# VectorE's share of the low expert weights, subtracted in two bursts

**Profiler page.** The page is one execution under the profiler, slowest core; times in us unless marked ns, Lnnn a source line. Parts: engine busy times, 40 slices in busy tenths (PEclk is TensorE's granted clock), DMA queues, the critical chain, the costliest instruction groups (busy, mean ns, idle before and its releaser), DMA issues.

```text
span 1033.5 us, 19169 instructions
## 1 busy us (share of the span) xinstructions
PE 840.7 (81%) x4512; PEld 701.0 (68%) x4513; DVE 630.6 (61%) x2235; ACT 454.5 (44%) x1066; POOL 590.7 (57%) x554
## 2 busy tenths in 40 slices
PE   7936869855875777777567968999999999999995
PEld 7803445544654566565456856898988989898994
DVE  6444555655665677766577869556566555656553
ACT  4323243464566446545644842343424343343331
POOL 1277777777777777777777002636356353535332
PEclk9967989987888788888878989999999999999998
DMA  7577666555555555555554244544343422222221
GB/s 249 174 247 250 203 190 190 139 175 183 147 136 141 135 150 137 140 147 135 142 150 130 63 141 141 122 91 90 71 102 68 113 36 41 41 39 36 39 41 21
DMA packets 81158, 128.87 MB, mean 125 GB/s; under 512 B 21372, under 2 KB 56705, under 8 KB 80593
## 3 DMA queue, kind: packets, MB, share of 16 engines
q0 software_dynamic: 30720, 69.90, 28.8%
q1 hardware_dynamic: 43161, 51.59, 16.3%
q10 hardware_dynamic: 7200, 6.56, 1.9%
HBM read 106.86 MB, written 17.86 MB: 121 GB/s over the span
## 4 chain that ended last, share of the span: by engine, by line
PE 60%; DVE 14%; DMA 10%; issue 7%; POOL 6%; DVEq 2%; ACT 0%; SPq 0%; POOLq 0%; ACTq 0%
PE bank L1445 20%; PE bank L1382 12%; DMA early<-ztab,early 7%; PE bank L1491 7%; POOL early L837 6%; PE bank L1343 4%; PE bank L1479 3%; PE bank L1498 3%; PE bank L1169 2%; DVE acc L1918 2%; PE bank L1185 2%; PE bank L1251 2%; PE bank L1254 2%; PE bank L1222 1%; DVE early L1861 1%
## 5 line engine op out<-in xcount | busy, mean ns | idle before, releaser
L837 POOL DMA_INDIRECT early<-ztab,early x416 | 397.4, 955 | 167.0 <-issue 125.0
L1445 PE MATMUL bank<-split_w,operands 128*128 x1344 | 247.4, 327 | 2.4 <-issue 1.9
L1382 PE MATMUL bank<-early,W 128*128 128x258 f32 x832 | 228.4, 425 | 6.4 <-DVE W L1895 6.1
L1445 PEld LDWEIGHTS bank<-split_w,operands 128*128 128x128 f32 x1344 | 210.0, 189 | 7.6 <-issue 5.5
L1382 PEld LDWEIGHTS bank<-early,W 128*128 128x128 f32 x832 | 168.2, 212 | 52.7 <-issue 23.9
L884 POOL DMA_INDIRECT xg<-ttab,slot_rows x56 | 58.3, 1040 | 225.6 <-DVE late L2089 153.4
L1058 ACT ACTIVATE W<-early 128x128 f32<-128x128 f32 x208 | 91.0, 484 | 125.3 <-PE bank L1382 122.0
L1343 PE MATMUL bank<-ident,early 128*16 128x128 f32 x104 | 23.6, 372 | 130.3 <-DVE early L1878 130.1
L877 POOL DMA_INDIRECT out_rows<-late,slot_rows x56 | 103.1, 1841 | 36.1 <-issue 15.4
L1343 PEld LDWEIGHTS bank<-ident,early 128*16 128x16 f32 x104 | 10.2, 118 | 141.8 <-DVE early L1878 138.7
L1138 ACT ACTIVATE late<-bank 128x384 f32<-128x384 f32 x56 | 27.3, 488 | 178.9 <-PE bank L1445 173.5
(11 more groups left out here) (243 smaller groups left out, 1412.4 us busy)
## 6 DMA issues: line engine op xcount, KB each, us to landing
W<-in_wt SPq DMA_DIRECT2D x26, 512.0 KB, 4.8
W<-in_experts SPq DMA_DIRECT2D x40, 266.5 KB
early<-ztab,early POOLq DMA_INDIRECT x416, 2.9
W<-in_experts SPq DMA_DIRECT2D x3, 2132.0 KB
early<-in_x SPq DMA_DIRECT2D x26, 128.0 KB, 2.2
early<-ztab SPq DMA_DIRECT2D x25, 128.0 KB
early<-late SPq DMA_DIRECT2D x25, 128.0 KB
out_rows<-early ACTq DMA_DIRECT2D x25, 128.0 KB, 1.8
```

What stands on the lines that cost most here:

```text
L837: nc.gpsimd.indirect_dma_start(out=zg[:, k * KG + c, :], out_offset=None, in_=ztab, in_offset=bass.IndirectOffsetOnAxis(ap=src_here[:, k / ...
L1382: last = mm(ps[2 + k // 2 % 2][:, 0:ZR], prob_hot[:, k % 3, c * P:(c + 1) * P], zg[:, k * KG + c, :], start=(k % 2 == 0 and c == 0), stop= ...
L1445: last = mm(bank[:, 0:n], x[:, (k % 2 * KC + c) * P:(k % 2 * KC + c + 1) * P], split_w[:, bass.ds(at + (part + w + c * H), n)], start=(i = ...
```

**Timings so far.**

- median of three runs: 1036.96 us
- profiled execution, its own time: 1035.33 us
- span of the profile: 1033.5 us
- TensorE busy, share of the span: 840.7 us, 81%
- VectorE busy: 630.6 us, 61%
- ScalarE busy: 454.5 us, 44%
- GpSimd busy: 590.7 us, 57%
- mean granted TensorE clock: 0.918
- chain that ended last: TensorE, VectorE: 60%, 14%

**Task.**

```python
h1 = jnp.einsum('nc,ehc->neh', flat, w1)      # C = 256, H = 682, E = 8
h3 = jnp.einsum('nc,ehc->neh', flat, w3)
h = jax.nn.silu(h1) * h3
y = jnp.einsum('neh,ech->nec', h, w2)
out = jnp.einsum('ne,nec->nc', gates, y)
```

**Patch.** VectorE's subtraction of 2842 columns becomes two of 1421, with the bounds in `BURSTS`. The first comes between the tokens' low part and the second product with SiLU, and holds the two waits; the second stays behind the gated product, without waits, and raises the semaphore that TensorE and the loads wait on. Each burst reads the table and branches for itself.

```diff
+BURSTS = ((0, WE // 3), (WE // 3, 2 * WE // 3))
...
+        def split_lo_part(v, e, part):
+            a, b = BURSTS[part]
+            low = split_w[:, bass.ds((e % 2) * (2 * WE) + (WE + a), b - a)]
+            high = split_w[:, bass.ds((e % 2) * (2 * WE) + a, b - a)]
+            return v.tensor_tensor(low, Wf[:, bass.ds((e % RAW) * WE + a, b - a)], high.bitcast(fp32), ALU.subtract)
...
-            def lo_piece(t, k, r):
+            def lo_burst(t, k, r):
                 if isinstance(t, int) and t < 2:
                     return
-                split_named(dve, split_both, t, lambda e: split_lo(dve, v, e, 0))
+
+                def work(e):
+                    dve.wait_ge(hi_split, 2 * e + 1)
+                    dve.wait_ge(lo_split[0], e)
+                    split_lo_part(v, e, 0)
+                split_named(dve, split_both, t, work)
+
+            def lo_rest(t, k, r):
+                if isinstance(t, int) and t < 2:
+                    return
+                split_named(dve, split_both, t, lambda e: split_lo_part(v, e, 1).then_inc(lo_split[0], 1))
...
-            run(dve, SLOTS, RING, 1, [(2, hidT_low), (1, hid_first), (0, xT_low), (1, hid_second), (2, gated),
-                                      (0, lo_piece)])
+            run(dve, SLOTS, RING, 1, [(2, hidT_low), (1, hid_first), (0, xT_low), (0, lo_burst), (1, hid_second),
+                                      (2, gated), (0, lo_rest)])
```

**After the run.** Change in run time: -0.46%.

| | before | changed |
|---|---|---|
| median time | 1036.92 us (7 runs) | 1031.89 us (7 runs, 1030.71 to 1033.16) |
| ratio | | 0.9954, 95% interval 0.9941 to 0.9968 |
| span of the profile | 1033.5 us | 1028.9 us |
| VectorE busy | 630.6 us | 631.2 us |

The account below looks back on a forecast made before the run. TensorE was taken to set the expert stage's pace. Per expert 1.0 to 1.4 us lost against 1.3 won, plus half to one us for other turns' look-ups, gave no change: 1037.0 us, within 1033.0 to 1041.0.

Parts of the forecast that it names:

- Where the loss was and how large it is: Expert stage, TensorE's turns: a low-weight subtraction costs about 1.3 us, six after the first two experts, some 8 us winnable.
- The second half ends in time: VectorE behind the gated product: second half ends no earlier than the whole did, but its deadline moves back with TensorE.
- the old wait: TensorE's low pass waits for VectorE's delayed low-part subtraction, 3.2 us in six waits; claimed to nearly go.
- The transposes wait about 1.0 us: TensorE's transposes of the second product with SiLU: that product ends near 933.36 us, so they wait about 1.0 us.
- 0.93 us of look-up: VectorE ahead of the first half: the expert's number, branch and waits cost 0.93 us, 5.6 us over six before.
- 1.47 us of slack: Between the second product with SiLU ending at 930.87 us and TensorE transposing its result from 932.34 us.
- The other way to the other side: Look-up at its new place costs 0.3 us, transposes wait 0.4, six turns regain 0.9 us each: about 1031.5; faster 0.20.

**Why the prediction was wrong: a look-up priced at a gap that it has only in one place.**

The forecast was no change, 1037.0 us within 1033.0 to 1041.0; measured were 1031.89 us and a ratio of 0.9954 (0.9941 to 0.9968).

The main cause of the gain is that half of VectorE's subtraction, 1.64 us, moved into time that was mostly slack, and that the second look-up of the expert's number, which came with it, cost next to nothing there. The half stands ahead of the second product with SiLU, whose result TensorE came to transpose 1.15 to 1.47 us after VectorE had it ready (1.23 on average of the six turns before), so only 0.46 us a turn comes out at the transposes (2.75 us over six turns). In return the low pass of the down product no longer waits for VectorE, and the six turns in which it did are 1.14 us shorter each (6.83 us over six). The net is 4.1 us, or 0.68 us for each expert, which is by how much earlier VectorE ends the whole subtraction (0.39 to 0.94 us, 0.68 on average, measured from the last transposes ahead of it). The 42 other turns of the stage didn't change (277.61 and 277.59 us).

- **Where the loss was and how large it is**: right. I had said about 1.3 us in each of six turns, 8 us in all. By the timeline these six turns took 48.13 us where six ordinary ones take 39.9, and the change took 6.8 us of the 8.2.
- **The second half ends in time**: right, but not for the reason given. I had said that the old wait nearly goes; the six turns fell to 41.30 us, 1.4 us over six ordinary ones. I had also said that the second half ends no earlier than the whole did, and that only the deadline moves back, since VectorE idles little in between. It ended 0.68 us earlier, and the deadline moved by 0.46. VectorE had idled 0.35 to 0.67 us ahead of the gated product, which is used now, and the second look-up, without the two waits, leaves a gap of 0.66 us where there had been 0.93. With a look-up of 0.93 us in front, that lead would have been used up; so this rests on the same term as the next step.
- **The transposes wait about 1.0 us**: wrong, and this is the step that failed. My sum was 1.56 us of burst + 0.93 us of look-up - 1.47 us of slack = 1.02 us. Measured on average of six: burst and look-up together put off the end of the product by 1.63 us, and of the 1.23 us of slack all but 0.06 could be used, so that 0.46 us is left. The term that was mis-sized is the look-up of the expert's number with its branch and waits. I took it from the gap of 0.93 us that stands ahead of the subtraction in the kernel before. A gap is what of a cost sticks out, though. There VectorE's sequencer reaches the look-up only after the last operation of the gated product has been given out, and that operation had waited for the one before it, so it has 0.48 us to hide under: from the start of that operation to the subtraction are 0.48 + 0.92 = 1.40 us. At the new place the operations ahead (0.56 and 0.42 us) were given out without a wait, the sequencer ran on under them, and the burst began with no gap in four of six turns and with one of 0.12 and 0.13 us in two.
- **The test of that**: with a wait in front of the look-up, so that it couldn't run ahead, the gap became 1.4 to 1.5 us and each of the six turns 1.43 us longer, and the kernel took 1043.4 us, 1.0075 of before. That gap is the 1.40 us just counted at the old place. With the same wait behind the look-up the gap was 0.52 to 0.55 us and the turns 0.54 us longer, so that 0.9 of the 1.4 us lie ahead of the wait. The look-up with its waits and addresses is thus worth about 1.4 us when nothing covers it, half as much again as I had priced it, and nearly nothing where operations run over it; the 0.93 us in my sum is only what sticks out of the 1.4 behind one operation of 0.48 us. A look-up alone at the new place left the kernel before where it was (0.9991, 0.9976 to 1.0007).
- **Two smaller slips** both made the wait look shorter, and so hid part of the first one. The 1.47 us of slack, read from one turn, was the largest of the six; the other five had 1.15 to 1.30. And a burst takes 1.64 us and not half of 3.12, 1.56. With these two right and the look-up at 0.93 us the sum would have given a wait of some 1.4 us, more than the 1.3 that there was to win.
- **The other way to the other side** came out near in its time: I had named 1031.5 us if the look-up cost 0.3 us and the transposes waited only 0.4 us. It named the right term, and its wait is close to the 0.46 us measured, but partly by luck: the look-up cost less than 0.3 us and the slack was smaller than 1.47. I gave it too small a chance.

The Trainium skill (Perfetto Trace Analysis, Sequencer Loop) says that the sequencer pushes engine instructions into a queue and executes control instructions itself. This trace agrees: the look-up shows a gap of 0 to 0.13 us behind two queued operations (up to 0.31 us with the whole subtraction there), up to 0.30 us with the burst on the other side of the second product with SiLU, and 0.66 us (without its two waits) to 0.93 us (with them) behind an operation that was held by a wait.

The runs also show that the place was not the only way to this gain. Cut in two but left at the old place, the subtraction gave 0.9997 (0.9989 to 1.0006): the move matters, not the cut. Moved whole it was 0.8% slower (1.0076), as it lengthened each of the six turns ahead by 1.99 us. With the first burst smaller (1066 of 2842 columns) the transposes' wait fell by 2.06 us in all and the low pass's rose by 1.92, and the ratio was 0.9949; with the first burst on the other side of the second product with SiLU the same trade was made in whole (2.9 less, 3.4 more, ratio 0.9965). VectorE is full from the tokens' low part to the next hidden values' low part in that turn, and a split between its two ends only chooses which wait shows it, as long as there are both to trade: with 2132 columns in the first burst the transposes' wait grew by 0.74 us a turn, the other turn had only 0.2 us each to give back, and the ratio was 0.9985. Full is meant with the 0.66 us gap of the second look-up in it, which no run took away. Less work there takes both all but away: with half of the columns on GpSimd the twelve turns took 81.8 instead of 85.2 us and the kernel 1030.6 us, 0.9935 of before. And with that share in one operation at the old place it took 1031.9 us (0.9955), as much as the two bursts gave.

What no version took away is some 1.2 us in the turns ahead of those six: three of them took 7.1, 7.1 and 6.9 us before any change, and there ScalarE's splitting of the high part runs just ahead of its copies for the transposed values, which I take for the cause; no experiment here touched that, and it is not shown.

**What to carry to other kernels.**

The idle time ahead of an operation is not the cost of the control work in it: ask what was running on the engine when the sequencer could begin, and count the operations ahead that were not themselves held by a wait. A wait that the engine puts on its own last result takes that cover away from everything behind it: 0.5 us where the addresses stood behind it, 1.4 us where the look-up did as well, and 0.03 us where nothing did. Where an engine is full for a stretch, moving work within the stretch trades one wait for another once the first idle time is used; moving work to an engine that has room took both waits all but away.

**What the hardware showed that I had not expected.**

TensorE's clock fell in the middle of the busiest stage. With the whole subtraction in front TensorE had no work from 887.5 to 889.7 us, and the granted clock was 0.52 from 889.6 to 893.0 us, the lower of the two levels (1.2 of 2.4 GHz), after 1.00 in the 17 us of work ahead and through the idle time itself. Columns are the stretch, its length, then the busy times (and instructions) of TensorE, its weight loads, VectorE, ScalarE and GpSimd, the clock and the transfers' share:

```profile
870.00:887.00 17.00, 16.92 (x108) 15.58 (x107) 8.77 (x21) 8.14 (x13) 5.81 (x5) 1.00 0.27 40
887.00:889.60 2.60, 0.49 (x3) 0.18 (x2) 2.60 (x4) 0.49 (x1) 0.00 (x0) 1.00 0.00 0
889.60:893.00 3.40, 3.32 (x13) 3.22 (x14) 2.01 (x6) 0.87 (x2) 1.89 (x2) 0.52 0.13 34
893.00:897.00 4.00, 4.00 (x27) 3.71 (x26) 1.63 (x5) 0.81 (x2) 4.00 (x2) 0.98 0.31 38
```

Six transposes took 1.53 instead of 0.82 us and six up products 2.27 instead of 1.31, so that the turn behind the wait was 8.31 instead of 6.7 us: the wait was paid once more in the next turn. It happened after one of six such waits, the one of 2.19 us, and not after one of 2.16; with the look-up held back, after one of six waits, of 1.74 us (a turn of 8.24 us, granted clock 0.50 from 842.0 to 844.3 us), and not after three of 1.78 to 1.80. So the length of the wait alone doesn't decide it. None of the turns of the changed kernel shows it, where these waits are 0.5 us at most.
